# Experts: a weight load that also waits for the latest scatter

## What was changed

Ahead of the load of `w1` for expert e + 5, SyncE's queue also waits until scatter e - 1 has landed. It works through its instructions in order, so the load of `w2` for expert e + 4 comes behind it.

```diff
             def expert(e):
                 if within(e, WB + 1):
                     sp.wait_ge(S["e_up"], e + 2)
+                    if e > 0:
+                        sp.wait_ge(S["added"], 16 * e)
                     load_expert("w1", w1_sb, e + WB + 1)
                 sp.wait_ge(S["e_down"], e + 1)
                 if within(e, WB):
```

## The program it belongs to

```python
idx, wts = _router(x, gate_w, e_bias)              # 6 experts of 64 for each token
shared = _relu2(x @ shared_up_w.T) @ shared_down_w.T
...
h = _relu2(jnp.einsum('ecd,eid->eci', xd, w1))     # 128 places of an expert, 512 -> 256
yd = jnp.einsum('eci,edi->ecd', h, w2)             # 256 -> 512
...
y_assign = yd[e_flat, slot] * gate
return jnp.zeros((T, D), x.dtype).at[tok].add(y_assign)
```

## Where the time went without the edit

| what | value |
|---|---|
| time, median of 3 runs | 1166.05 us (1162.09 to 1168.02) |
| the profiled execution: time | 1161.61 us |
| the profiled execution: span | 1159.8 us |
| TensorE (PE) busy | 1083.4 us, 93% |
| VectorE (DVE) busy | 819.9 us, 71% |
| ScalarE (ACT) busy | 751.5 us, 65% |
| GpSimd (POOL) busy | 365.5 us, 32% |
| SyncE's DMA queue (q1), share of 16 engines | 37.7% |
| GpSimd's DMA queue (q0), share of 16 engines | 30.5% |

### Profiler output for the unedited kernel

How to read it: one execution, slowest core, us unless ns; L and a number is a source line. 1 busy time by engine, 2 the same in 40 slices (tenths; PEclk the granted TensorE clock), 3 DMA queues, 4 the chain that set the end, 5 groups by cost and what they waited for, 6 DMA issues and landing times.

```text
span 1159.8 us, 16362 instructions
## 1 busy us (share of the span) xinstructions
PE 1083.4 (93%) x5208; PEld 804.6 (69%) x5208; DVE 819.9 (71%) x1927; ACT 751.5 (65%) x1309; POOL 365.5 (32%) x326
## 2 busy tenths in 40 slices
PE   5989999999999976998999899999999999999983
PEld 3546657475665632766877678888888888888851
DVE  4699999999999977887979744454454445445393
ACT  2677889899999887853252345665575566556252
POOL 2021432323242222200000035454545445453264
PEclk9989999999999988998999999999999999999996
DMA  8433365563636557993342269999999999997897
GB/s 322 165 83 73 54 147 115 148 147 82 145 77 124 109 131 218 267 327 119 125 149 78 80 180 262 245 267 277 255 252 284 260 246 268 272 264 199 229 348 284
DMA packets 89765, 222.52 MB, mean 192 GB/s; under 512 B 11344, under 2 KB 11472, under 8 KB 87248
## 3 DMA queue, kind: packets, MB, share of 16 engines
q1 hardware_dynamic: 60720, 156.98, 37.7%
q0 software_dynamic: 28960, 64.50, 30.5%
HBM read 145.93 MB, written 59.28 MB: 177 GB/s over the span
## 4 chain that ended last, share of the span: by engine, by line
PE 53%; DVE 4%; issue 2%; ACT 1%; POOL 1%; DMA 0%; POOLq 0%; DVEq 0%; ACTq 0%
PE bank L906 10%; PE bank L717 5%; PE bank L719 5%; PE bank L718 5%; PE bank L735 5%; PE bank L737 5%; PE bank L736 5%; PE bank L921 3%; PE bank L922 3%; PE bank L923 3%; PE bank L895 2%; DVE stats L2621 1%; PE bank L559 1%; PE bank L549 1%; PE bank L591 1%
## 5 line engine op out<-in xcount | busy, mean ns | idle before, releaser
L1821 POOL DMA_INDIRECT ysh<-k_sb,mixf x64 | 137.2, 2144 | 41.4 <-DMA ysh<-k_sb,mixf 21.1
L1797 POOL DMA_INDIRECT xres<-h,mixf x48 | 47.6, 992 | 305.3 <-DVE mixf L2540 185.1
L648 PE MATMUL bank<-mix_ring,weights 128*128 128x512 f32 x288 | 126.5, 594 | 1.9 <-DVE mix_ring L1933 1.9
L666 PE MATMUL bank<-weights,rw 128*128 128x512 f32 x256 | 116.4, 609 | 8.1 <-ACT sr L1023 5.1
L1274 ACT ACTIVATE k_sb<-bank 128x512 f32<-128x512 f32 x64 | 38.2, 598 | 112.8 <-PE bank L719 112.8
L2554 DVE TENSOR_TENSOR run_max<-run_max 128x256 f32<-128x256 f32 x64 | 27.3, 426 | 117.3 <-ACT e_split L1611 117.3
L717 PE MATMUL bank<-h_high,ffn_w 128*128 128x512 f32 x256 | 103.2, 403 | 2.7 <-ACT k_sb L1274 1.4
L735 PE MATMUL bank<-ffn_w,s_split 128*128 128x512 f32 x256 | 102.5, 400 | 0.0
L648 PEld LDWEIGHTS bank<-mix_ring,weights 128*128 128x128 f32 x288 | 54.7, 191 | 68.3 <-issue 65.2
L737 PE MATMUL bank<-ffn_w,s_split 128*128 128x512 f32 x256 | 101.0, 394 | 0.0
L736 PE MATMUL bank<-ffn_w,s_split 128*128 128x512 f32 x256 | 100.9, 394 | 0.0
(11 more groups left out here) (258 smaller groups left out, 2742.1 us busy)
## 6 DMA issues: line engine op xcount, KB each, us to landing
wkv<-in_w SPq DMA_DIRECT2D x96, 512.0 KB, 4.9
state<-in_w SPq DMA_DIRECT2D x32, 512.0 KB, 5.0
wkv<-recur POOLq DMA_DIRECT2D x62, 256.0 KB, 4.0
h<-xres SPq DMA_DIRECT2D x8, 1024.0 KB, 4.4
xin<-h SPq DMA_DIRECT2D x8, 1024.0 KB, 8.1
xin<-in_x SPq DMA_DIRECT2D x7, 1024.0 KB, 9.0
xres<-in_x POOLq DMA_DIRECT2D x7, 1024.0 KB, 11.2
x<-xres SPq DMA_DIRECT2D x7, 1024.0 KB, 6.4
```

Source lines behind the costliest of these rows:

```text
L648: mm = pe.matmul(bank[:, d, :], W(j)[:, ck, d * P:(d + 1) * P], mix_slot(4 * j + ck), start=(ck == 0), stop=(ck == CK - 1))
L666: mm = pe.matmul(odd[:, s, :], rw[:, ck, s * P:(s + 1) * P], W(3)[:, ck, :], start=(ck == 0), stop=(ck == CK - 1))
L1821: pool.indirect_dma_start(t["ysh"], bass.IndirectOffsetOnAxis(ap=scatter_token[:, e % IB:e % IB + 1], axis=0), e_out[q], None, compute_op= ...
```

## A guess before measuring

TensorE, busy throughout the experts, was taken to set the pace; no work was removed, and the likeliest sum was 0 to 4 us added. The forecast was 1168 us, range 1160 to 1190 us.

## On the chip

Change in run time: +4.2%.

With the change the kernel takes 1213.38 us (median of 4 runs, 1211.5 to 1217.78) against 1164.56 us for the kernel before in the same comparison: a ratio of 1.0424, 95% interval 1.0393 to 1.0455. It is slower by 49 us.

What follows compares the result with a forecast made beforehand.

Steps and rivals of the forecast that it cites:

- a scatter beside both loads and a gather: Expert steps: estimated to land after 5.8 to 6.3 us, which with 0.3 us to issue just fits the step.
- about 1 us ahead of the next scatter: Expert steps: where both weight loads, 1 MB together, would start, running beside nearly all of that scatter.
- the rings of four: Expert buffers: claimed to hide about 13 us of the 35 us that a slow chain of scatters would add.
- the delay of the weights: Expert weight loads: issued 2.7 and 1.3 us later, about 25 us before use, so costing nothing by itself.
- The way to the other side: Scatter chain: 7.0 us instead of 6.4 for some 59 experts, ending near 1188 us; slower by over 0.5%: chance 0.38.
- no change: Whole kernel: time within 0.5% of the kernel before, chance 0.56.

## Afterwards

### Why the prediction was wrong

The main cause of the 49 us is a lock between two queues. The scatters are a chain: each must land before the next may go. Before the change a scatter landed 5.6 us after its issue (median) in a step of 6.4 us, so the chain had under 1 us to spare. The change releases 1 MB of weights by the same event that releases the next scatter, its predecessor's landing. All three then start within 0.4 us, the scatter lands after 6.7 us (median), and the step is 7.24 us in place of 6.34 (63 steps, 56 us, of which 51 are in the span). That this is the cause, and not the overlap by itself, was shown by tying the same two loads to the product of the expert instead: scatters still took up to 8.3 us, and the time was 1165.23 us, that of the kernel before. That it acts through the chain was shown by two chains with a buffer each, the loads still tied to the latest landing: scatters took 8.5 us, and the time was 1161.66 us.

Point by point:

- That a scatter beside both loads and a gather lands after 5.8 to 6.3 us, and with 0.3 us to issue just fits into the step: this failed. The measured median is 6.7 us. The estimate came from the end of the experts, where a scatter of 5.3 us ran beside a 1 MB load. That load was issued ahead of the scatter, no gather ran beside them, and no load waited for a landing. With 576 KB in place of 1 MB behind the wait, the scatter took 6.0 us and the kernel 1167.34 us, so what the chain can bear lies between these two sizes.
- The deeper error: the prediction put the loads at a fixed place, "about 1 us ahead of the next scatter". That place belongs to a chain on time. A late scatter moves the loads with it, up to the next scatter, which makes that one later. With 1 MB the state, once entered, holds itself, as its steps of 6.9 us and more are longer than TensorE's 6.4. With 576 KB it did not: a chain slowed to 7.47 us a step by further loads then ran at 5.93 us and caught up. With the wait moved to the scatter before the latest and the full 1 MB, one run kept the old steps of 6.4 us for 300 us and then, after two late scatters, stayed at 7.1 us to the end of the loads.
- That the rings of four (buffers for the gathered rows and the scaled products) hide about 13 us of a slow chain: this failed too. TensorE did run ahead, the last product was ready 18 us before its scatter went. But the sums can't be read until the last scatter has landed (the queue waited 24.0 us for it, 7.7 us before the change), so what the rings hid came back at the end: of the 56 us, 51 are in the span.
- Right: the delay of the weights costs next to nothing. ScalarE waited 5.6 us for them in all the experts. What TensorE waited for, 29 us, were gathered rows, since GpSimd issues gathers in one program order with the waiting scatters.
- The way to the other side that the prediction named, a chain of scatters at 7.0 us a step and 1188 us, was the one that came, and it was given less weight than no change. It was short by 0.24 us a step, and by the 13 us. The first comes from 12 steps in which a further 256 KB of activations follow the loads, a load that the sum left out: they took 8.5 us each, the others 6.9 us. These 12 steps make some 26 of the 56 us over steps of 6.34.

The page "DMA: Bandwidth & Descriptors" of the Trainium skill says, under "Issuing engines are not separate DMA queues", that transfers started by different engines end up on the same 16 DMA engines and interleave. The trace agrees: in the half microsecond from 847.0 us of the changed kernel 11 packets of SyncE's queue (the loads) and 38 of GpSimd's (scatter and gather) are under way together, at a share of 1.10.

### What to carry to other kernels

Before a prefetch is made to wait for the landing of a serial chain (an accumulating scatter, a store that must land before the next), compare the chain's landing with the step: with 5.6 us of 6.4 there is no room for a megabyte that starts with it. Tie a prefetch to an event of the engine that sets the pace, where a late transfer can be made good, not to an event of the chain that the prefetch itself slows. And when such a wait is costed, ask where the transfer lands if the chain is already late, since that place, not the one in the trace on time, is the state that it may settle in: it stays there if the chain's step with the transfer beside it is longer than the step of the engine that sets the pace. Then look at the end of the chain, where hidden delay is paid.

### What the runs showed of the hardware that was not expected

- The same transfers behind another wait used the DMA engines less. In the changed kernel they moved 229 GB/s at a share of 0.80 over 720 to 1040 us, in the kernel before 262 GB/s at 0.94. In the step looked at closely, the changed kernel left them idle for about 1 us after both landings.
- A full share says little on bytes. In the changed kernel a half microsecond of weight loads alone (from 845.0 us, 62 packets, all of SyncE's queue) moved 402 GB/s at a share of 1.02, one of the scatter and gather with some packets of the loads (from 847.0 us) 213 GB/s at 1.10. In the kernel before, all 19 packets of the half microsecond from 853.5 us are of GpSimd's queue, the scatter and the end of a gather; the engines count as 0.90 busy at 99 GB/s (windows; last two columns):

```profile
853.50:854.00 0.50, 0.50 (x4) 0.41 (x3) 0.00 (x0) 0.47 (x2) 0.00 (x0) 1.00 0.90 99
```

The page "DMA: Bandwidth & Descriptors" of the Trainium skill gives, under "Specifications", 435 GB/s as the ceiling of the fabric at SBUF. The loads come near it, with 402 GB/s; the half microsecond of the accumulating scatter and the end of a gather stays under a quarter of it with engines that count as busy.
